# A transformer block with two cross attentions: a second key-stack tile, used in turn, and values of the small heads in 9 columns

## The diff under test

The key stack of B gets two tiles (`TURNS`), batch b using tile b % 2, and its load waits for the exponents of batch b - 2 instead of b - 1, in the plan and in the queue. The values' tile has 9 columns a head instead of 32, in both small attentions, so that a `pv8` matmul writes 9 of the 32 rows of its strip. VectorE clears all of PSUM once at the start, and TensorE waits for that. GpSimd fills one tile more with ones at the start.

```diff
 SLOTS = {"X": 4, "F": 4, "B": 7}
+TURNS = {"F": 1, "B": 2}
@@ plan_k
-    plan_stack(p, "K", b, 1.85, 3, ("ACT", "K", "kk", b, 0), ("PE", "B", "e8", b - 1, 2 * NPAIR - 1))
+    plan_stack(p, "K", b, 1.85, 3, ("ACT", "K", "kk", b, 0), ("PE", "B", "e8", b - 2, 2 * NPAIR - 1))
@@ build
-        k8 = {s: sb("k8" + s, [P, NPAIR, KEYS[s]], BF16) for s in "FB"}
-        v8 = {s: sb("v8" + s, [P, KEYS[s] // P, H8, 32]) for s in "FB"}
+        k8 = {s: [sb(f"k8{s}{n}", [P, NPAIR, KEYS[s]], BF16) for n in range(TURNS[s])] for s in "FB"}
+        v8 = {s: sb("v8" + s, [P, KEYS[s] // P, H8, D8 + 1]) for s in "FB"}
...
-        MEMSETS = 7
+        MEMSETS = 8
@@ load_parts
-                sp.wait_ge(*is_full(to, "e8", b - 1, NPAIR * KEYS[to] // SEQ - 1))
+                sp.wait_ge(*is_full(to, "e8", b - (2 if s == "K" else 1), NPAIR * KEYS[to] // SEQ - 1))
...
-                        engine.dma_start(k8[to][r:r + KROWS], k_d[s].rearrange("j (d p i) n -> i (j d) p n", i=2, p=NPAIR)[i])\
+                        engine.dma_start(k8[to][b % TURNS[to]][r:r + KROWS], k_d[s].rearrange("j (d p i) n -> i (j d) p n", i=2, p=NPAIR)[i])\
@@ tensor (mx8 and e8 read k8[s][b % TURNS[s]] instead of k8[s])
             pe.wait_ge(w_first, W_FIRST)
+            pe.wait_ge(ps_set, 1)
...
-                            last = mm(ps[32 * i:32 * i + 32, 0:SEQ], v8[s][:, c, h, :], prob[s][(NPAIR * KEYS[s] // SEQ * b + u) % SLOTS[s]][:, o:o + SEQ],
+                            last = mm(ps[32 * i:32 * i + D8 + 1, 0:SEQ], v8[s][:, c, h, :], prob[s][(NPAIR * KEYS[s] // SEQ * b + u) % SLOTS[s]][:, o:o + SEQ],
                                       start=(c == 0), stop=(c == n - 1), tile_position=(0, 32 * i))
@@ vector
             dve = Waiter(engine)
+            nc.vector.memset(psum[:], 0.0).then_inc(ps_set, 1)
@@ gpsimd
-            for tile in (cT["X"], ones, cT["K"], k8["F"], k8["B"], v8["F"], v8["B"]):
+            for tile in (cT["X"], ones, cT["K"], *k8["F"], *k8["B"], v8["F"], v8["B"]):
                 engine.memset(tile[:], 1.0).then_inc(c_set, 1)
```

More of the change, by code:

```diff
@@ L392, in build @@
         S = {s: {n: sem(n + s) for n in COUNTS[s]} for s in COUNTS}
-        w_first, w_loaded, c_set, tanh_done, bias_done = sem("w_first"), sem("w_loaded"), sem("c_set"), sem("tanh_done"), sem("bias_done")
+        w_first, w_loaded, c_set, tanh_done, bias_done, ps_set = sem("w_first"), sem("w_loaded"), sem("c_set"), sem("tanh_done"), sem("bias_done"), sem("ps_set")
         fold_ps, fold_ev = sem("fold_ps"), sem("fold_ev")
@@ L614, in _ @@
                                 last = mm(ps[:, o:o + SEQ], q8[s][64 * i:64 * i + KROWS, k, t * P:(t + 1) * P],
-                                          k8[s][64 * i:64 * i + KROWS, k, :], start=True, stop=True)
+                                          k8[s][b % TURNS[s]][64 * i:64 * i + KROWS, k, :], start=True, stop=True)
                     else:
@@ L620, in _ @@
                             last = mm(ps[:, KV * i:KV * (i + 1)], q8[s][64 * i:64 * i + KROWS, p, t * P:(t + 1) * P],
-                                      k8[s][64 * i:64 * i + KROWS, p, :], start=True, stop=True)
+                                      k8[s][b % TURNS[s]][64 * i:64 * i + KROWS, p, :], start=True, stop=True)
                 elif name == "mT8":
@@ L639, in _ @@
                             last = mm(ps[:, 512 * i + SEQ * c:512 * i + SEQ * (c + 1)],
-                                      k8[s][64 * i:64 * i + MROWS, p, (c0 + c) * P:(c0 + c + 1) * P],
+                                      k8[s][b % TURNS[s]][64 * i:64 * i + MROWS, p, (c0 + c) * P:(c0 + c + 1) * P],
                                       q8[s][64 * i:64 * i + MROWS, p, :], start=True, stop=True)
```

## The computation

```python
x = x + tanh(g_xattn[0]) * L0_xattn(layernorm(x), ctx)   # "X": 8 heads of 64, 512 keys of 96 features
x = x + tanh(g_ffn[0])   * L0_ffn(layernorm(x))          # "F": self attention, 16 heads of 8, plus top-2 of 8 experts
x = x + tanh(g_xattn[1]) * L1_xattn(layernorm(x), ctx)   # "B": 16 heads of 8, 512 keys (key side: "K")
x = x + tanh(g_ffn[1])   * L1_ffn(layernorm(x))          # "C": top-2 of 8 experts

# inside L1_xattn (L0_ffn has the same attention over its own 256 tokens)
q = x @ Wq + bq
k, v = split(y @ Wkv + bkv)
attn = softmax(einsum('bhqd,bhkd->bhqk', q, k) / sqrt(8))
out = einsum('bhqk,bhkd->bhqd', attn, v) @ Wo + bo
```

## The kernel as it stood

| what | before |
|---|---|
| time, median of 3 runs | 926.0 us |
| span of the profiled execution | 931.0 us |
| TensorE matmul (PE) busy | 764.6 us, 82% |
| TensorE weight load (PEld) busy | 406.8 us, 44% |
| VectorE (DVE) busy | 634.9 us, 68% |
| ScalarE (ACT) busy | 353.3 us, 38% |
| GpSimd (POOL) busy | 299.8 us, 32% |
| chain that ended last: PE, DVE, DMA, DMA-issuing queue (SPq) | 52%, 22%, 12%, 6% |

### Profiler output for the unedited kernel

How to read it: one execution, slowest core, us unless ns; L and a number is a source line. 1 busy time by engine, 2 the same in 40 slices (tenths; PEclk the granted TensorE clock), 3 DMA queues, 4 the chain that set the end, 5 groups by cost and what they waited for, 6 DMA issues and landing times.

```text
span 931.0 us, 13102 instructions
## 1 busy us (share of the span) xinstructions
PE 764.6 (82%) x5120; PEld 406.8 (44%) x5120; DVE 634.9 (68%) x1216; ACT 353.3 (38%) x444; POOL 299.8 (32%) x422
## 2 busy tenths in 40 slices
PE   4679798988999779987899799978898876786583
PEld 2355564644564245532464245534463433242231
DVE  0615577898655787678787988788556786964724
ACT  1324226214535234532545244632534244263060
POOL 5043442532244014332164135322244120333033
PEclk9879799998789788996899899996889778688587
DMA  5310300400303013030403023030503043023000
GB/s 146 76 35 15 69 10 10 101 11 6 74 15 57 11 54 77 12 57 6 113 18 60 9 66 71 21 42 8 128 1 54 1 108 78 2 68 57 2 1 12
DMA packets 64734, 40.95 MB, mean 44 GB/s; under 512 B 4912, under 2 KB 62776, under 8 KB 64664
## 3 DMA queue, kind: packets, MB, share of 16 engines
q1 hardware_dynamic: 64672, 40.12, 19.8%
HBM read 22.99 MB, written 17.10 MB: 43 GB/s over the span
## 4 chain that ended last, share of the span: by engine, by line
PE 52%; DVE 22%; DMA 12%; SPq 6%; ACT 4%; issue 2%; POOL 2%; POOLq 0%; DVEq 0%
PE psum L564 12%; DVE mx8B L903 12%; PE psum L651 8%; PE psum L571 6%; DMA q8B<-q_dB 6%; PE psum L607 5%; PE psum L639 3%; DVE mxA L826 3%; PE psum L545 3%; PE psum L555 2%; DMA qA<-mrow_d 2%; DMA k8F<-k_dF 2%; PE psum L614 2%; PE psum L620 2%; PE psum L550 1%
## 5 line engine op out<-in xcount | busy, mean ns | idle before, releaser
L903 DVE TENSOR_REDUCE mx8B<-psum 128x2 f32<-128x1024 f32 x128 | 149.9, 1214 | 42.0 <-PE psum L620 41.8
L564 PE MATMUL psum<-qA,cTX 97*128 97x256 f32 x512 | 146.7, 438 | 15.9 <-DMA qA<-mrow_d 12.8
L717 ACT ACTIVATE probB<-psum 128x1024 f32<-128x1024 f32 x128 | 125.7, 1026 | 53.9 <-PE psum L639 53.5
L951 POOL TENSOR_TENSOR half<-probX 128x512 f32<-128x512 f32 x64 | 81.5, 1274 | 165.7 <-ACT probX L704 164.9
L564 PEld LDWEIGHTS psum<-qA,cTX 97*128 97x128 f32 x512 | 106.1, 216 | 46.0 <-issue 21.8
L704 ACT ACTIVATE probX<-psum 128x1024 f32<-128x1024 f32 x64 | 65.6, 1024 | 158.4 <-PE psum L564 158.4
L620 PE MATMUL psum<-k8B,q8B 48*128 48x512 bf16 x256 | 60.8, 476 | 58.5 <-DVE mx8B L903 27.6
L717 ACT ACTIVATE probF<-psum 128x1024 f32<-128x1024 f32 x64 | 64.5, 1025 | 105.6 <-PE psum L639 104.0
L898 DVE TENSOR_REDUCE mx8F<-psum 128x4 f32<-128x1024 f32 x64 | 77.0, 1220 | 35.8 <-PE psum L614 35.7
L834 DVE RECIPROCAL rden<-psum 128x256 f32<-128x256 f32 x32 | 56.2, 1757 | 55.7 <-PE psum L575 55.6
L826 DVE TENSOR_REDUCE mxA<-psum 128x2 f32<-128x1024 f32 x64 | 76.9, 1216 | 13.5 <-PE psum L555 13.3
(11 more groups left out here) (191 smaller groups left out, 1129.7 us busy)
## 6 DMA issues: line engine op xcount, KB each, us to landing
k8B<-k_dK SPq DMA_DIRECT2D x16, 384.0 KB, 6.1
k_dK<-partsK SPq DMA_DIRECT2D x8, 384.0 KB, 4.0
q8F<-q_dF SPq DMA_DIRECT2D x16, 192.0 KB, 4.5
k8F<-k_dF SPq DMA_DIRECT2D x16, 192.0 KB, 4.9
q8B<-q_dB SPq DMA_DIRECT2D x16, 192.0 KB, 7.4
k_dK<-partsK SPq DMA_DIRECT2D x8, 256.0 KB, 4.0
cTX<-in_ctxT SPq DMA_DIRECT2D x8, 192.0 KB, 2.4
cTK<-in_ctxT SPq DMA_DIRECT2D x8, 192.0 KB, 2.5
```

The costliest lines, as they stand in the source:

```text
L564: last = mm(ps[:, c * SEQ:(c + 1) * SEQ], cT["X"][:, c * P:(c + 1) * P], qA[:, k, :], start=True, stop=True)
L717: nc.scalar.activation(prob[s][(units * b + k) % SLOTS[s]][:], ps, ACT.Exp, scale=float(D8) ** -0.5).then_inc(done["ACT"], 1)
L903: nc.vector.tensor_reduce(mx8[s][:, t, 2 * p:2 * p + 2], ps.rearrange("p (i n) -> p i n", i=2), AX.X, ALU.max, negate=True).then_inc(drain ...
L951: link("X", engine.tensor_tensor(half[:], p[:, 0:2 * SEQ], p[:, 2 * SEQ:], ALU.add))
```

## On the chip

Run time went down by 3.0%.

| | before | after |
|---|---|---|
| time, median of 4 runs each | 923.87 us (916.1 to 927.47) | 895.57 us (895.43 to 898.63) |
| ratio, 95% interval | | 0.9704 [0.965, 0.9759] |
| span of the profiled execution | 931.0 us | 893.8 us |
| PE, DVE busy | 764.6, 634.9 us | 753.3, 636.3 us |
| chain: PE, DVE, DMA, SPq | 52, 22, 12, 6% | 54, 27, 5, 4% |

The kernel is 28.3 us faster by the medians, almost twice the forecast of 15; against the 926.0 us from which the forecast started, it is 30.4 us. The work is the same: VectorE is as busy as before, and TensorE runs as many matmuls, busy 11.3 us less at a mean granted clock of 0.875 instead of 0.861. What has gone in the main is waiting: the chain has 12% DMA before and 5% after.

The account below looks back on a forecast made before the run. The prediction took TensorE as the main limit, with the kernel waiting on a hand-over where the change acts. Half of 29 us, 15, plus nothing for clearing PSUM gave 926 - 15 = 911 us, 8 times in 10 between 890 and 931.

Parts of the forecast that it names:

- the forecast of 15: Hand-overs before the maxima of the second cross attention: half of at most 29 us counted as gain, 15 us.
- Two key issues of about 0.65 us leave the hand-over: Second cross attention, before each batch's maxima: key loads run earlier with two tiles, saving 1.3 us a batch.
- the query loads land in something nearer 4.5 us than 7.4: Same hand-over: query loads, travelling alone, land faster, saving 2.9 us a batch.
- 4.2 were summed: Saving per batch at the hand-over: 1.3 us of key issues plus 2.9 us of query landing.
- At most 29 us over seven batches, of which half is counted, 15: Hand-overs of the second cross attention: 4.2 us a batch over seven batches, 29 us at most, 15 us counted.
- The first reason for halving: At the hand-over, VectorE's row of maxima follows at once; given for counting 15 of 29 us.
- The second reason: At the hand-over, the query tile still turns over on the same exponent unit; given for counting 15 of 29 us.
- The narrow values bring 0 to 2 us: Weight loads of the values shorten from 118 ns to about 100 ns, mostly hidden under matmuls: 0 to 2 us.
- Clearing PSUM costs nothing: At the start, clearing all of PSUM lies under the wait for the first weights: nothing.
- The way to a slower kernel: In-order queue, engines replanned: key stores and loads precede another stage's loads, 3 us in five or six batches, about 942 us.

## Looking back

### Why the place was right and the size was not

The main cause of the measured outcome is the one that was forecast: the key loads no longer stand in the hand-over between two batches of the second cross attention. With the key loads put back directly ahead of the query loads, and all else as in the change, the kernel took 919.55 us; with the change as it is, 891.98 us on the same chip. With the change in the old order of the engines it took 893.41 us, so the new order is not what made the gain.

- *Two key issues of about 0.65 us leave the hand-over, and the query loads land in something nearer 4.5 us than 7.4.* Right, and better than that: they land in 3.7 us. On the chain one hand-over, from its first issue to the landing, took 9.71 us before and 4.71 after: 5.0 us less, where 4.2 were summed. While key and query loads travelled together the DMA engines were 0.81 busy in the four microseconds before the landing; with the query loads alone they were 0.41 busy. The Trainium skill, DMA: Bandwidth & Descriptors, Rules for kernel authors, says that two transfers to disjoint halves of the partitions serialize, since each spreads over the same 16 engines. The trace agrees in so far as the query halves took twice as long when the key halves were under way; no run here loaded one half of a tile without the other.
- *At most 29 us over seven batches, of which half is counted, 15.* This is the step that failed, a discount with no row behind it. The gain was 28.3 us by the medians (0.9704, interval 0.965 to 0.9759). The first reason for halving was that VectorE's row of maxima follows at once and would limit the batch next. But VectorE was starved by the same wait: its idle time before those maxima was 42.0 us before and 14.0 after, and the maxima did not hold TensorE up more than they had, with 44 waits of 27.6 us in all before and 44 of 24.0 after. The second reason was that the query tile still turns over on the last exponents. It does, but a landing of 3.7 us is nearly covered by other jobs: TensorE's matmuls waited 26.0 us for it before, in seven waits, and 2.5 us after, in three. (The 36.8 us in 9 waits that the prediction read for this counts 10.8 us in 2 waits of weight loads beside the matmuls.)
- *That 28.3 us came out so near the 29 is luck.* With the 3.7 us that were measured, the same sum gives 1.3 + 3.7 = 5.0 us a batch and 35 us over seven, of which about four fifths came.
- *What was not in the sum: TensorE's clock behind the wait.* In the kernel before, the granted clock in the four microseconds after the seven landings was 0.50, 0.67, 1.00, 1.00, 0.57, 0.50 and 0.50; in the change it is 1.00 at six and 0.84 at one. With the loads put back, one hand-over had 4.8 us more waiting and 2.2 us more in the same jobs after it. The Trainium skill, TensorE: Matmul & The Clock Gate, Loop structure matters more than you think, counts a long DMA wait between matmuls as what lets TensorE fall to the low clock; the trace agrees, with 1.00 after work and 0.50 after the wait. Over the whole run no gain of clock shows between these two kernels: all matmuls together were busy 746.0 us with the loads put back and 746.5 in the change, and TensorE's idle time fell by 29.9 us (from 171.6 to 141.7), where the spans of the two profiles differ by 29.4. So by TensorE's own account the gain is waiting, and the clock that was won behind the landings was lost in other stages, for a reason that stays open.
- *The narrow values bring 0 to 2 us.* Right: alone they gave 924.53 us against 925.46, ratio 0.9991 with an interval of 0.9943 to 1.0038. In the changed kernel their weight loads take 96 ns instead of 118, near the 100 that was estimated, and their matmuls 416 ns as before. What they bring is room: 8,832 bytes of a partition, more than the 8,192 of the second key tile.
- *Clearing PSUM costs nothing.* The trace agrees: VectorE was done with it 5.1 us into the span, and TensorE's first matmul waited for weights until 10.8 us (10.6 before).
- *The way to a slower kernel: key loads ahead of another stage's loads in the queue.* It happened, but once. In the changed kernel the key loads of the second batch stand ahead of the row of maxima of the first batch's first attention, and its exponents waited 12.7 us for that row instead of 7.1. With the change in the old order of the engines the longest such wait was 7.0 us, and the kernel took about the same time, so this loss did not decide the outcome.

### What to carry to other kernels

When one resource is turned over between two batches, ask which of the loads behind it truly depend on the turn, and give the others a buffer of their own: a head start of 6.2 us was enough here, and one of 2.6 us was not. Before discounting such a gain, look at whether the engine that is said to limit next is itself idle in that stretch; here every engine waited, and about four fifths of the time taken out of the hand-over came off the kernel. And look at the matmuls behind a landing: they can be slower than the same matmuls elsewhere when the granted clock has fallen, but add up all of them before counting that as a gain.

### What the runs showed of the hardware

The matmuls right behind a wait of 5.69 us took 1.5 to 1.8 times as long as the same matmuls behind a wait of 0.91 us (3.02 against 1.95 us, 2.07 against 1.13). A shorter wait need not do this: in the kernel before, TensorE went on at a granted clock of 1.00 after waits of 2.86 and 2.69 us for the query loads. It isn't a sharp line: after another such wait of 2.72 us the granted clock was 0.67. In 32-column strips a matmul writing 9 rows took as long as one writing 32, 416 ns by the mean either way; only its weight load was shorter, 96 against 118 ns.
